# Softplus from PSUM in place of its long form, in a mamba, MoE and attention kernel with new instruction orders

## The edit

Softplus of `dt` becomes one ScalarE activation of each PSUM bank, with its own table, and VectorE's steps of it go away; all four gate silus stand among the convolution's silus, which moves the gate matmuls and their PSUM banks; the orders of all four engines in the second and third block are new. The instructions of the third block are the same in number and kind.

```diff
--- before.py
+++ after.py
@@ -55,6 +55,7 @@
 
 
 LN_EXP, SILU, ATAN = "natural_log_exp_and_others", "silu_and_others", "sigmoid_and_others"
+SOFTPLUS = "softplus_and_others"
 
 
 VEC = {}
@@ WEAVE, second block: all four orders are new; ScalarE's and GpSimd's in full
-        "act": "x1 l1 x1 l1 x1 l17 x2 l5 x1 l1 x1 l1 x1 l2 x1 l1 x1 l2 x1 l2 x1 l1 x4 l1 x2 l3 x3 ",
-        "pool": "l15 x1 l1 x3 l1 ",
+        "act": ("l2 x2 l2 x1 l13 x1 l2 x1 l1 x1 l1 x1 l2 x1 l2 x1 l1 x2 l1 x1 l1 x2 l1 x5 l3 x2 "),
+        "pool": ("l16 x1 l1 x3 "),
...
@@ WEAVE, third block: all four orders are new; ScalarE's and GpSimd's in full
-        "act": "x2 a1 x1 a4 x1 a1 x1 a3 x1 a2 x1 a3 x1 a2 x1 a3 x1 a2 x1 a3 x1 a2 x7 a5 x1 a7 x1 a19 x1 a5 x7 a34 "
-               "x8 ",
-        "pool": "a11 x4 a21 ",
+        "act": ("x3 a2 x1 a1 x1 a5 x2 a4 x1 a3 x1 a1 x1 a2 x1 a3 x2 a2 x3 a1 x1 a1 x2 a3 x1 a6 x1 a27 x1 "
+               "a2 x1 a1 x1 a6 x1 a2 x1 a6 x1 a2 x1 a8 x1 a8 x8 "),
+        "pool": ("a11 x3 a1 x1 a20 "),
...
@@ -181,10 +186,9 @@
 def mamba_steps():
 
     s = [("x_stats",), ("x_rstd",), ("u_stats",), ("u_norm",), ("ln_turn",), ("in_x", 0), ("in_x", 1), ("conv", 0), ("in_x", 2),
-         ("conv", 1), ("in_x", 3), ("conv", 2), ("gate_mm", 0), ("conv_silu", 0), ("gate_silu", 0), ("gate_mm", 1), ("conv", 3),
-         ("conv_silu", 1), ("gate_silu", 1), ("conv_silu", 2), ("conv_silu", 3), ("x_proj",), ("skip",), ("dt_proj",),
-         ("gate_mm", 2), ("gate_mm", 3), ("sp_exp", 0), ("sp_exp", 1), ("sp_log", 0), ("sp_log", 1), ("sp_inv", 0), ("sp_inv", 1),
-         ("gate_silu", 2), ("gate_silu", 3), ("b_row", 0), ("c_row", 0), ("decay", 0), ("decay", 1)]
+         ("conv", 1), ("in_x", 3), ("conv", 2), ("gate_mm", 0), ("gate_mm", 1), ("gate_mm", 2), ("conv_silu", 0), ("gate_silu", 0),
+         ("conv", 3), ("gate_silu", 1), ("conv_silu", 1), ("gate_silu", 2), ("gate_mm", 3), ("conv_silu", 2), ("gate_silu", 3),
+         ("conv_silu", 3), ("x_proj",), ("skip",), ("dt_proj",), ("dx", 0), ("dx", 1), ("b_row", 0), ("c_row", 0), ("decay", 0), ("decay", 1)]
     for n in range(NS):
         s += [("u", n)]
         s += [("c_row", n)] if n else []
@@ -357,8 +361,7 @@
         gate_ready = sem("gate_ready"); gate_silu_done = sem("gate_silu_done")
         conv_ready = sem("conv_ready"); xc_ready = sem("xc_ready"); skip_ready = sem("skip_ready")
         bc_mm = sem("bc_mm"); bc_ready = sem("bc_ready"); dtr_ready = sem("dtr_ready")
-        dt_mm = sem("dt_mm"); dt_taken = sem("dt_taken")
-        sp_e = sem("sp_e"); sp_one = sem("sp_one"); sp_ln = sem("sp_ln"); sp_fix = sem("sp_fix"); sp_rec = sem("sp_rec")
+        dt_mm = sem("dt_mm")
         delta_ready = sem("delta_ready"); dx_ready = sem("dx_ready"); decay_zero = sem("decay_zero")
         b_row_ready = sem("b_row_ready"); c_row_ready = sem("c_row_ready"); decay_ready = sem("decay_ready")
         u_done = sem("u_done"); scan_done = sem("scan_done"); weighed = sem("weighed"); y_added = sem("y_added")
@@ -423,12 +426,11 @@
 
         xpad = both[:].rearrange("p a c t -> p (a c t)")[:, 0:C * (T + KC - 1)].rearrange("p (c t) -> p c t", c=C)
         va, ha = decay[:, 1, 0:2, :].rearrange("p c (j d) -> p (c j) d", d=D), decay[:, 0, 2:4, :]
-        soft, soft1 = state[:, 0], decay[:, 1]
         xc = state[:, 1]
         N = 2 * NS
 
         def gate_bank(c):
-            return pb[:, c] if c < 2 else pa[:, 3 - c]
+            return pb[:, c] if c < 2 else pa[:, 1]
 
 
         def block_of(name, streams, mamba=None, moe=None, direct=False, ffn=(), qkv=None, att=None, starts=False):
@@ -563,32 +565,14 @@
                         dve.tensor_copy(bc3[2 * N:3 * N, :], bc_rest[2 * N:3 * N, :]).then_inc(bc_ready, 1)
 
 
-                    def sp_exp(hf):
-                        dve.wait_ge(sp_e, hf + 1)
-                        dve.tensor_scalar(soft1[:, half(hf)], soft[:, half(hf)], 1.0, None, ALU.add).then_inc(sp_one, 1)
-
-                    def sp_log(hf):
-                        dve.wait_ge(sp_one, hf + 1)
-                        dve.scalar_tensor_tensor(out=soft[:, half(hf)], in0=soft1[:, half(hf)], scalar=-1.0,
-                                                 in1=soft[:, half(hf)], op0=ALU.add, op1=ALU.subtract).then_inc(sp_fix, 1)
-
-                    def sp_inv(hf):
+                    def dx_(hf):
                         a = half(hf)
                         if hf == 0:
-                            dve.wait_ge(sp_fix, 2)
-                        dve.wait_ge(sp_rec, hf + 1)
-                        cha.step(dve.tensor_tensor(soft[:, a], soft[:, a], soft1[:, a], ALU.mult))
-                        cha.step(dve.tensor_tensor(soft[:, a], dx[:, a], soft[:, a], ALU.subtract))
-                        if hf == 0:
 
                             dve.wait_ge(gate_ready, C)
-                            cha.inc(dve.memset(decay[:, 0, :, 0:1], 0.0))
-                        dve.scalar_tensor_tensor(out=delta[:, a], in0=delta[:, a], scalar=0.0, in1=soft[:, a],
-                                                 op0=ALU.max, op1=ALU.add).then_inc(delta_ready, 1)
-                        dve.wait_ge(delta_ready, hf + 1)
+                            dve.memset(decay[:, :, :, 0:1], 0.0).then_inc(decay_zero, 1)
+                        dve.wait_ge(delta_ready, 2 * hf + 2)
                         dve.tensor_tensor(dx[:, a], delta[:, a], xc[:, a], ALU.mult).then_inc(dx_ready, 1)
-                        if hf == 1:
-                            dve.memset(decay[:, 1, :, 0:1], 0.0).then_inc(decay_zero, 1)
 
 
                     def u(n):
@@ -941,36 +925,20 @@
                         act.activation(dtr[0:DTR, :], pa[3 * N:3 * N + DTR, 0], ACT.Copy).then_inc(dtr_ready, 1)
 
                     def dt_proj():
+                        tables.use(SOFTPLUS)
                         for c in range(C):
                             act.wait_ge(dt_mm, c + 1)
-                            act.activation(delta[:, c], pb[:, c], ACT.Identity, bias=v("dt_proj_b", c))
-                            act.activation(soft[:, c], pb[:, c], ACT.Abs, bias=v("dt_proj_b", c)).then_inc(dt_taken, 1)
-
-                    def sp_exp(hf):
-                        tables.use(LN_EXP)
-                        act.wait_ge(dt_taken, 2 * hf + 2)
-                        act.activation(soft[:, half(hf)], soft[:, half(hf)], ACT.Exp, scale=-1.0).then_inc(sp_e, 1)
-
-                    def sp_log(hf):
-                        tables.use(LN_EXP)
-                        act.wait_ge(sp_one, hf + 1)
-                        act.activation(dx[:, half(hf)], soft1[:, half(hf)], ACT.Ln).then_inc(sp_ln, 1)
-
-                    def sp_inv(hf):
-                        tables.use(LN_EXP)
-                        act.wait_ge(sp_ln, hf + 1)
-                        act.wait_ge(sp_fix, hf + 1)
-                        act.activation(soft1[:, half(hf)], dx[:, half(hf)], ACT.Exp, scale=-1.0).then_inc(sp_rec, 1)
+                            act.activation(delta[:, c], pb[:, c], ACT.Softplus, bias=v("dt_proj_b", c)).then_inc(delta_ready, 1)
 
                     def decay_(n):
                         tables.use(LN_EXP)
-                        if n == 1:
+                        if n == 0:
                             act.wait_ge(decay_zero, 1)
                         if n >= 2:
                             act.wait_ge(scan_done, n - 1)
                         for c in range(C):
                             if n == 0:
-                                act.wait_ge(delta_ready, c // 2 + 1)
+                                act.wait_ge(delta_ready, c + 1)
                             last = act.activation(decay[:, n % 2, c, 1:], delta[:, c, 1:], ACT.Exp, scale=neg_a[:, c, n:n + 1])
                         last.then_inc(decay_ready, 1)
                         if starts and n == 0:
@@ -1132,7 +1099,7 @@
                         if c == 2:
                             pe.wait_ge(in_taken, C)
                         if c == 3:
-                            pe.wait_ge(bc_ready, 1)
+                            pe.wait_ge(gate_silu_done, C - 1)
                         for k in range(KD):
                             last = pe.matmul(gate_bank(c), w_in[:, k, (C + c) * P:(C + c + 1) * P], ha[:, k],
                                              start=k == 0, stop=k == KD - 1)
@@ -1216,7 +1183,7 @@
                                 pe.wait_ge(h1_ready, i - FE + 1)
                             else:
 
-                                pe.wait_ge(dt_taken, f + 1)
+                                pe.wait_ge(delta_ready, f + 1)
                         else:
                             bank = pb[:, i % UB]
                             if i >= UB:
```

(5 more changed lines are left out.)

## The computation

```python
def _mamba(x, ...):                       # DI = 512, NS = 16, DTR = 16
    xz = x @ in_proj_w.T + in_proj_b
    xi, z = (xz[..., :DI], xz[..., DI:])
    xc = _silu(conv_b + sum((conv_w[:, k] * xp[:, k:k + T, :] for k in range(KC))))
    proj = xc @ x_proj_w.T                # dt_r, Bm, Cm
    dt = jax.nn.softplus(dt_r @ dt_proj_w.T + dt_proj_b)
    A = -jnp.exp(A_log)
    def step(h, inp):
        dA = jnp.exp(dtt[:, :, None] * A)
        h = dA * h + (dtt * xt)[:, :, None] * Bt[:, None, :]
        y = jnp.einsum('bdn,bn->bd', h, Ct)
    y = (ys + xc * D_skip) * _silu(z)
    return y @ out_proj_w.T

x = x + block_a(layernorm(x))             # layernorm, mamba, residual, layernorm, MoE, residual
x = x + ffn(layernorm(x))                 # down(silu(gate) * up), hidden 768
x = x + attention(layernorm(x))           # 16 heads; score = (1 + arccos(cos)) ** -3.2, normed by rows and columns
x = x + ffn(layernorm(x))
```

## Baseline

| what | before |
|---|---|
| time, median of 3 | 1087.84 us |
| span of the profiled execution, slowest core | 1087.0 us |
| spans of the 8 cores | 1079.9 to 1087.0 us |
| TensorE busy | 635.3 us (58%) |
| VectorE busy | 776.9 us (71%) |
| ScalarE busy | 615.2 us (57%) |
| GpSimd busy | 236.3 us (22%) |
| ScalarE's table loads (line 97) | 65, 83.4 us busy |
| scans (line 610) | 32, 142.0 us busy |

### One profiled run, no edit

The page is one execution under the profiler, slowest core; times in us unless marked ns, Lnnn a source line. Parts: engine busy times, 40 slices in busy tenths (PEclk is TensorE's granted clock), DMA queues, the critical chain, the costliest instruction groups (busy, mean ns, idle before and its releaser), DMA issues.

```text
span 1087.0 us, 6199 instructions; the slowest of 8 cores (1079.9 to 1087.0 us)
## 1 busy us (share of the span) xinstructions
PE 635.3 (58%) x2072; PEld 345.6 (32%) x2072; DVE 776.9 (71%) x856; ACT 615.2 (57%) x462; POOL 236.3 (22%) x96
## 2 busy tenths in 40 slices
PE   3711111259999959571379999884326686402278
PEld 1200000144566644341136666352101334100045
DVE  4699999866499999994385844968848496842432
ACT  1762222014776525200259998689757999999401
POOL 0224444302024344340030110113103030311000
PEclk9855555567999978786569999998556688656589
DMA  8000000020122100003702228000170700000000
GB/s 258 0 0 0 0 0 0 1 78 1 39 78 78 39 1 0 1 0 86 127 19 59 78 58 97 1 1 0 58 78 0 77 1 20 1 0 0 0 1 19
DMA packets 18287, 36.76 MB, mean 34 GB/s; under 512 B 2104, under 2 KB 12864, under 8 KB 17872
## 3 DMA queue, kind: packets, MB, share of 16 engines
q1 hardware_dynamic: 18256, 36.38, 15.6%
HBM read 32.17 MB, written 4.19 MB: 33 GB/s over the span
## 4 chain that ended last, share of the span: by engine, by line
PE 22%; ACT 11%; DVE 11%; issue 4%; DMA 1%; POOL 1%; SPq 1%; DVEq 0%; ACTq 0%
PE pb L1225 5%; PE pb L1237 5%; DVE n_c L821 3%; ACT score L1061 3%; ACT score L1056 3%; PE pb L1253 3%; DVE score L807 2%; PE pb L1270 2%; ACT score L1051 2%; PE pb L1322 2%; PE pb L1263 2%; DVE score L814 1%; ACT log_m L1040 1%; ACT score L1066 1%; DMA k_stack<-qk_parts 1%
## 5 line engine op out<-in xcount | busy, mean ns | idle before, releaser
L1107 POOL TENSOR_TENSOR score<-score,log_m 128x2048 f32<-128x2048 f32 x16 | 72.8, 4547 | 387.1 <-ACT score L1042 387.1
L974 ACT ACTIVATE decay<-delta_dx,neg_a 128x511 f32<-128x511 f32 x128 | 81.7, 709 | 129.9 <-DVE state L610 127.4
L610 DVE TENSOR_TENSOR_SCAN state<-decay,state 128x2048 f32<-128x2048 f32 x32 | 142.0, 4439 | 0.8
L97 ACT ACT_TABLE_LOAD x65 | 83.4, 1283 | 76.6 <-PEq L399 74.8
L1237 PE MATMUL pb<-w,h 128*128 128x256 f32 x512 | 114.9, 379 | 0.0
L1225 PE MATMUL pb<-mt,w 128*128 128x512 f32 x256 | 114.8, 596 | 0.0
L821 DVE TENSOR_REDUCE n_c<-score 128x4 f32<-128x2048 f32 x32 | 72.1, 2277 | 46.7 <-ACT score L1066 46.7
L1094 POOL TENSOR_TENSOR y<-y,state 128x1024 f32<-128x1024 f32 x30 | 71.0, 2366 | 151.6 <-DVE state L610 151.6
L1237 PEld LDWEIGHTS pb<-w,h 128*128 128x128 f32 x512 | 97.2, 190 | 19.8 <-issue 5.9
L1322 PE MATMUL pb<-score,v_n 128*32 128x512 f32 x256 | 40.3, 788 | 108.1 <-DVE v_n L834 108.1
L1091 POOL TENSOR_TENSOR y<-y,state 128x1024 f32<-128x1024 f32 x30 | 70.8, 2362 | 85.5 <-DVE state L617 84.1
(11 more groups left out here) (173 smaller groups left out, 1055.5 us busy)
## 6 DMA issues: line engine op xcount, KB each, us to landing
w<-in_w SPq DMA_DIRECT2D x32, 512.0 KB, 3.6
q_stack<-qk_parts SPq DMA_DIRECT2D x32, 128.0 KB, 8.9
k_stack<-qk_parts SPq DMA_DIRECT2D x32, 128.0 KB, 9.6
qk_parts<-w_in_xa SPq DMA_DIRECT2D x1, 1536.0 KB, 5.5
qk_parts<-qk_part SPq DMA_DIRECT2D x1, 1536.0 KB, 5.5
w_in_xa<-in_x SPq DMA_DIRECT2D x2, 512.0 KB, 4.5
w_in_xa<-in_w_in SPq DMA_DIRECT2D x1, 1024.0 KB, 7.5
out<-x_res SPq DMA_DIRECT2D x2, 512.0 KB, 3.0
```

Of the source, the lines that this page charges most:

```text
L97: self.act.preload_act_table_set(name)
L610: dve.tensor_tensor_scan(out=flat, data0=decay[:, n % 2].rearrange("p c t -> p (c t)"), data1=flat, initial=0.0, op0=ALU.mult, op1=ALU.add ...
L974: last = act.activation(decay[:, n % 2, c, 1:], delta[:, c, 1:], ACT.Exp, scale=neg_a[:, c, n:n + 1])
```

## Expected

Where the change acts, one chain was taken to bound the kernel, not an engine's total. By block, 1087.8 - 14.5 - 22 - 5 = 1046 us, 8 times in 10 between 1026 and 1064.

## Timing with the edit

Run time went down by 6.1%.

The changed kernel takes 1022.58 us (1021.76 to 1023.38) against 1087.31 us (1086.57 to 1087.96), each the median of 4 runs, a ratio of 0.9391 (95% interval 0.9354 to 0.9428): 65 us less, where 42 were forecast, and below the range of 1026 to 1064.

The account below looks back on a forecast made before the run.

Parts of the forecast that it names:

- the estimate of 48.7: First block: scan of state 0 starts near 48.7 us instead of 63.88, after four softplus activations paced by dt matmuls.
- what is freed there is nearly all worth its time: Second block, after the softplus stretch: VectorE busy 86.4 of 90 us, TensorE limits somewhat; 22 of 28 us counted.
- the term for recovered idling: Third block: finer order may recover some earlier idling; 5 us counted, from 15 lost to 20 won.
- little to gain late: Third block, second half: ScalarE is busy 147.6 of 155 us, so little can be gained there.
- a finer spread of the feed-forward: Third block: first sequence's feed-forward spread over the second's attention may recover earlier idling; within the 5 us term.
- The other side: Third block: in-order engines wait for each other, delaying second sequence's attention over 45 us; near 1096 us; slower: 0.04.

## Looking back

### Why the prediction was right in the first block and wrong in the other two

**The main cause.** The kernel became 65 us faster (1087.31 to 1022.58 us) mostly by its new instruction orders and by what they let the shorter softplus do, not by the shorter softplus as such. By block the gain is 14.8, 29.4 and 23.3 us (medians over the cores of one profiled execution, 67.5 together), where 14.5, 22 and 5 were forecast: most of what the forecast lacked is the third block's. With the third block's old order put back the block took 556.5 us again, so all of its 23.3 us are the order. With the second block's old order put back under the new softplus, it took 302.0 us against 302.6 before, so softplus alone (with its moved gate silus) gave 0.6 us there; the new order under the old softplus gave 12.7; the remaining 16.1 us need both.

**First block: right in its size, in part by luck.** The prediction took the stretch from the last cast to the first scan, replaced the long softplus by four activations paced by the dt matmuls, and came to 14.5 us. Measured: 14.8. Nothing runs beside the mamba there, and the whole gain lies ahead of the first scan: it began at 48.91 us against 63.88, and from there to the end of the block both kernels took 161.4 to 161.5 us (slowest cores). The scan came 0.2 us from the estimate of 48.7, but by another way. The low-rank input of the dt matmuls was there 2.3 us later than before (38.89 against 36.56, where at most 1.3 was allowed for the moved gate silus). The eight dt matmuls then took 3.81 us and not 6.65, at a granted clock of 0.92 (38 to 44 us, near the upper level of 2.4 GHz) against 0.61 (36 to 44 us, nearer the lower one of 1.2 GHz). Two table loads of 1.28 us, not one, stood ahead of the first softplus, so the activations ran one behind the other from 42.09 to 44.51 and the matmuls did not pace them. And VectorE, whose casts ended later, set the start of the scan: its first u ended at 48.87, the decays already at 48.38. The misses cancelled. No run took this block apart.

**Second block: the step that failed is "what is freed there is nearly all worth its time".** It counted 28 us of idling and work on VectorE and took 22 of them, because VectorE was busy 86.4 of 90 us later on, and it put the block's new order at nothing, without a reason. But while the experts run, TensorE is busy 40 of 40 us, and in the old order each state's product and scan stood between the mixing of one expert and the next on an engine that takes its steps in order. Up to state 4 the experts' pace on TensorE was the mamba's pace: with the new softplus in the old order, VectorE had its 28 us and spent 17.4 of them in one wait for the first expert's down matmuls; the product of state 4 began 113.4 us into the block, against 113.6 before. Moving just the first two states ahead of the experts, which starts the loop 20 us sooner, left the block at 301.2 us and state 4 at 113.3: the freed time only moved to the next mixing. The forecast read VectorE's busy share from the window where the loop was running; the waits arose ahead of it, where TensorE is busy 39 of 40 us and VectorE, with the new softplus in the old order, 13.8.

The new order starts the states under the first experts: VectorE is busy 35.1 of those same 40 us. Under this order the shorter softplus is worth 16.7 us (289.9 to 273.2 us), not far from the 22 forecast; without the order it is worth nothing that shows. State 8 begins at 127 us instead of 157, the last expert's mixing is not later (157.4 against 164.7), and the mamba ends at 228.8 instead of 250.1: 21.3 us. The rest is its end: gating, output projection and handing over lay ahead of the store of q and k, and now lie under the store and reload, which the barrier waits for anyway. Put back ahead, they made the block 6.9 us longer. 21.3 + 6.9 is 28.2 us, against 27.9 on that core (301.3 to 273.4).

**Third block: the step that failed is the term for recovered idling, sized at 5 us against 23.3 measured, and its source.** The prediction saw ScalarE at 147.6 of 155 us late in the block and concluded that there was little to gain late. That part held: from the first log_m of the second sequence to the end, the block takes 266.8 us against 267.0 (core 0). The gain lay ahead of it (269.3 us against 289.2), where the prediction counted on a finer spread of the feed-forward. What it did not see is that ScalarE ran out of work between the attention of the two sequences. Before, the score matmuls of the second sequence stood behind the sums and the values matmul of the first one's last group, on TensorE and on VectorE, and that group's sums need ScalarE's last exponential: ScalarE finished it, waited 16.45 us while the others worked off the chain, and only then had scores. With the scores moved ahead there was no wait at that place. With this one placement put back the wait was 15.35 us and the kernel 1040.4 us, the block 16.9 us longer. That is 17 of the 23 us; the other 6 were not taken apart by a run. In the traces ScalarE has six table loads less in the block (37 and 31, 1.28 us each) and 8 us less busy time, which is of that size, and the kernel with this one placement put back kept both; that they are the cause is not shown.

The move needed the second sequence's q and k earlier as well. They were stored 250.8 us after the block's start before and 232.2 us after (same core), and the first score matmul then still waited 3.85 us for the reload. How much the old store time alone would cost was not tried.

**The other side.** The feared collision of in-order engines in the new third block, with over 45 us lost, did not come; the same mechanism worked the other way, since it was the old order that had it.

### What to carry to other kernels

Give every order that a change moves a term of its own. Before counting a freed microsecond in an interleaved stage, ask which step stands next in the same engine's fixed order and what that step waits for: a shortcut behind another stream's bottleneck becomes a wait, and pays only once the steps behind it are moved as well. Where two phases follow each other on a busy engine (here the attention of two sequences), let the producers of the second phase's inputs stand ahead of the consumers of the first phase's last result. Put work that nothing waits for under the transfer that the barrier waits for.

### What the runs showed of the hardware beyond that

The switch to softplus costs ScalarE two table loads in a row here, 39.50 to 40.78 and 40.79 to 42.07 us, the second attributed to the activation's own line: the table that the kernel asks for was followed by another, in both mambas (2 loads at line 931, 2.6 us, on every core). Which table either one is, the trace does not tell, and no run here removed the first. The Trainium skill's page "ScalarE: Activation LUTs", section "What ACT_TABLE_LOAD costs", puts a load at about 1283 ns; the trace has 1283 ns for each. That page counts a drain of about 1380 ns with each switch. Here the last softplus ends at 44.51, the load starts at 44.52 and the next activation at 45.82: a switch takes 1.3 us from activation to activation, with no drain on either side, and the measurement decides.

In the third block before, a VectorE instruction stood still beside a GpSimd one. The timeline (core 4):

```profile
761.54 4.69 POOL L1107 TENSOR_TENSOR score<-score,log_m 128x2048 f32<-128x2048 f32 x1 [4.68 <-ACT score L1042]
761.77 6.62 DVE L784 TENSOR_TENSOR h<-h,ss 128x2048 f32<-128x2048 f32 x1
```

The same VectorE instruction took 2.28 us in the second block, and 2.28 to 2.29 both times in the kernel after; the 6.61 to 6.62 us stand on all eight cores before. Here it began 0.23 us after GpSimd's and ended 2.2 us after it: it is as long as a wait to the end of GpSimd's (4.5 us) and nearly its normal time. The Trainium skill's page "SBUF — State Buffer", section "Who interferes with whom", says that a VectorE instruction with two inputs in SBUF contends with a GpSimd instruction that reads SBUF; by that rule, the trace agrees. It lay on the way to the second sequence's q and k, and the new order avoids it.
